# Last stage on whole fp32 operands, with tanh for gelu and gates, one product of slot keys, and selection from the bank

## The diff under test

- The operands of the last stage stay whole fp32: each turned row is copied once into xq, and one product replaces three. The tiles of the layers' operands give their space to the new ones.
- ScalarE normalises the first four rows; the statistics of a batch follow its addition directly.
- The router's two matrices are multiplied into the slot keys once (M). One product per batch of 128 rows gives both scores side by side; a row of ones in the query and log_rel in the keys add the bias.
- The largest eight are found and marked in the PSUM bank itself, and one operation (add, then minimum) leaves the chosen scores.
- Gelu and both sigmoids are written with tanh. GpSimd has only the row additions left.
- The last weighted sums are issued in pairs, and the second half's exponentials are turned two batches at a time.

```diff
...
+        KM = sb("KM", [128, 2 * SLOTS])
+        keys = KM[0:BOT, SLOTS:2 * SLOTS]
...
+        with ExitStack() as layers_only:
+            def operand(name, shape):
+                return layers_only.enter_context(nc.sbuf_tensor(name, shape, F32R))
+            xT = [operand(f"xT_{p}", [128, C, T]) for p in ("hi", "lo")]
+            W = {n: [operand(f"w{n}_{p}", [128, ITEM]) for p in ("hi", "lo")] for n in ("QA", "QB", "KV", "O")}
+        xq = sb("xq", [128, C, T])
+        expT = sb("expT", [128, T])
+        chosen = sb("chosen", [128, B, SLOTS])
+        picked = sb("picked", [128, B, SLOTS])
+        late_rows = sb("late_rows", [128, 4, D])
+        wrT = sb("wrT", [RDIM, BOT])
...
+        def tail_row(b):
+            buf, bank = row_of(b)
+            if b >= 4:
+                buf = late_rows[:, b - 4, :]
+            return buf, bank
+        def pair_scores(side):
+            return score_both[:].rearrange("p (b e n) -> p b e n", b=4, e=2)[:, :, side, :]
+        OUT_BANKS = [ring[3], ring[0], ring[1], ring[2], score[0], turned[0], turned[1], score[1]]
...
+            def row(b):
+                act.activation(tail_row(b)[0], xs[:, b, :], ACT.Identity, bias=rrms[:, b:b + 1],
+                               scale=rstd[:, b:b + 1]).then_inc(y_ready, 1)
+            def turned_row(b):
+                act.wait_ge(y_turned, 3 * B + b + 1)
+                act.activation(xq[:, :, b * S:(b + 1) * S], tail_row(b)[1][:].rearrange("p (c t) -> p c t", c=C),
+                               ACT.Copy).then_inc(y_hi, 1)
...
+            def slot_exp(b):
+                p = picked[:, b, :]
+                act.activation(p, p, ACT.Exp, bias=col[:, 10, b:b + 1], accum_out=col[:, 11, b:b + 1]).then_inc(tail_act, 1)
+                done(f"exp{b}")
...
+            out_of("vd", vd, ring[1][0:VB, 0:SLOTS], "vd")
+            out_of("rk", rk[:], ring[2][0:RDIM, 0:SLOTS], "rk")
+            out_of("wrT", wrT[:], ring[3][0:RDIM, 0:BOT], "wrT")
+            act.wait_ge(ones_ready, 1)
+            out_of("query0", query[0:BOT, halves(0)], ring[0][0:BOT, :], "qb0")
+            out_of("M", KM[0:BOT, 0:SLOTS], ring[2][0:BOT, 0:SLOTS], "M", scale=float(BOT) ** 0.5 * float(RDIM) ** -0.5)
+            out_of("gmat", gmat, ring[3][:], "gmat")
+            turned_row(6)
+            turned_row(7)
+            act.wait_ge(tail_dve, TD["msq"])
+            act.activation(col[:, 1, :], col[:, 0, :], ACT.Ln, bias=allones[:, 0:1]).then_inc(tail_act, 1)
+            done("log")
+            out_of("query1", query[0:BOT, halves(1)], ring[0][0:BOT, :], "qb1")
+            act.wait_ge(tail_dve, TD["amax0"])
+            for b in range(4):
+                slot_exp(b)
+            for u in range(2):
+                bottleneck(u)
+                hidden_tanh(u)
+            out_of("wT0", expT[:, halves(0)], turned[0][:], "turned0")
+            act.wait_ge(tail_dve, TD["halves"])
+            act.wait_ge(tail_pe, TP["learned"])
+            act.activation(col[:, 3, :], turned[0][:, 0:B], ACT.Tanh, bias=col[:, 2, 4:5], scale=0.25).then_inc(tail_act, 1)
+            done("tanh_l")
+            act.wait_ge(tail_dve, TD["amax1"])
+            slot_exp(4)
+            slot_exp(5)
+            act.wait_ge(tail_dve, TD["u3"])
+            act.activation(col[:, 8, :], col[:, 7, :], ACT.Tanh, bias=col[:, 2, 3:4], scale=0.5).then_inc(tail_act, 1)
+            done("tanh_g")
+            slot_exp(6)
+            slot_exp(7)
+            out_of("wT1a", expT[:, HALF:HALF + 2 * S], turned[1][:, 0:2 * S], "turned1a")
+            out_of("wT1b", expT[:, HALF + 2 * S:2 * HALF], score[1][:, 2 * S:4 * S], "turned1b")
...
+            pe.matmul(ring[2][0:RDIM, 0:SLOTS], wr[:], keys, start=True, stop=True).then_inc(tail_pe, 1)
+            pe.transpose(ring[3][0:RDIM, 0:BOT], wr[:], ident[0:BOT, 0:BOT]).then_inc(tail_pe, 1)
+            pe.wait_ge(raw_in[SLOT[TAIL_ITEM]], 16 * loads(TAIL_ITEM))
+            wq = raw[SLOT[TAIL_ITEM]][:, 0:C * BOT].rearrange("p (c d) -> p c d", c=C)
+            wu = raw[SLOT[TAIL_ITEM]][:, C * BOT:C * (BOT + 128)].rearrange("p (c d) -> p c d", c=C)
+            def queries(b, at):
                 for c in range(C):
-                    for p, (a, b) in enumerate(PARTS):
-                        mm = pe.matmul(bank[0:m, :], w[a][:, c, :], xT[b][:, c, u * HALF:(u + 1) * HALF],
...
+                    mm = pe.matmul(ring[0][0:BOT, at:at + 2 * S], wq[:, c, :], xq[:, c, b * S:(b + 2) * S],
+                                   start=(c == 0), stop=(c == C - 1))
                 mm.then_inc(tail_pe, 1)
...
+            def bottleneck(u):
+                for c in range(C):
+                    mm = pe.matmul(ring[1 + u][:], wu[:, c, :], xq[:, c, u * HALF:(u + 1) * HALF], start=(c == 0), stop=(c == C - 1))
+                mm.then_inc(tail_pe, 1)
+            def slot_scores(u):
                 pe.wait_ge(tail_act, TA[f"query{u}"])
...
+                for t in range(4):
+                    at = (4 * u + t) * S
+                    mm = pe.matmul(score_both[:, t * 2 * SLOTS:(t + 1) * 2 * SLOTS], query[0:BOT + 1, at:at + S], KM[0:BOT + 1, :],
+                                   start=True, stop=True)
+                mm.then_inc(tail_pe, 1)
+            def turn_exponentials(bank, batches):
+                for b in batches:
+                    mm = pe.transpose(bank[:, b % 4 * S:(b % 4 + 1) * S], picked[:, b, :], ident[:])
+                mm.then_inc(tail_pe, 1)
+            def weighted_sum(b):
+                pe.matmul(OUT_BANKS[b][:], expT[:, b * S:(b + 1) * S], gmat, start=True, stop=True).then_inc(tail_pe, 1)
+            pe.wait_ge(y_hi, 3 * B + 2)
+            queries(0, 0)
+            pe.wait_ge(y_hi, 3 * B + 4)
+            queries(2, 2 * S)
+            pe.wait_ge(tail_act, TA["wrT"])
+            pe.matmul(ring[2][0:BOT, 0:SLOTS], wrT[:], rk[:], start=True, stop=True).then_inc(tail_pe, 1)
             pe.matmul(ring[3][:], vd, wvu, start=True, stop=True).then_inc(tail_pe, 1)
             turn_rows(3, range(4, B))
...
+            pe.wait_ge(tail_act, TA["M"])
+            pe.wait_ge(y_hi, 3 * B + 6)
+            slot_scores(0)
+            pe.wait_ge(y_lo, 3 * B + 2)
+            queries(4, 0)
+            queries(6, 2 * S)
+            bottleneck(0)
             pe.wait_ge(tail_dve, TD["logsum"])
...
+            pe.matmul(turned[1][:, 0:1], allones[:], col[:, 2, 0:1], start=True, stop=True).then_inc(tail_pe, 1)
+            bottleneck(1)
+            pe.wait_ge(tail_dve, TD["selected0"])
+            slot_scores(1)
+            pe.wait_ge(tail_act, TA["exp3"])
+            turn_exponentials(turned[0], range(4))
+            pe.wait_ge(tail_act, TA["wT0"])
+            weighted_sum(0)
+            weighted_sum(1)
+            for u in range(2):
+                pe.wait_ge(tail_dve, TD[f"gelu{u}"])
                 for t in range(4):
...
+                    mm = pe.matmul(turned[0][:, 4 * u + t:4 * u + t + 1], rot[:, u, t * S:(t + 1) * S], tcols[:, 1:2], start=True, stop=True)
             mm.then_inc(tail_pe, 1)
...
+            weighted_sum(2)
+            weighted_sum(3)
+            pe.wait_ge(tail_dve, TD["mean"])
+            pe.wait_ge(tail_act, TA["exp5"])
+            turn_exponentials(turned[1], (4, 5))
+            pe.wait_ge(tail_act, TA["exp7"])
+            pe.wait_ge(tail_dve, TD["selected1"])
+            turn_exponentials(score[1], (6, 7))
+            pe.wait_ge(tail_act, TA["wT1a"])
+            pe.wait_ge(tail_dve, TD["selected1"])
+            weighted_sum(4)
+            weighted_sum(5)
...
+            def added_rows(b, count):
+                stats_of(b, count)
+                if b == 3:
                     variance(0)
+                elif b == 4:
+                    tail_roots(0)
+                    dve.scalar_tensor_tensor(rrms[:, 0:4], mv[:, 0:4, 0], -1.0, rstd[:, 0:4], ALU.mult, ALU.mult).then_inc(norm_ready, 1)
+            def tail_roots(h):
+                hs = slice(4 * h, 4 * h + 4)
+                dve.wait_ge(ln_sqrt, 6 + h + 1)
+                dve.reciprocal(rstd[:, hs], sd[:, hs]).then_inc(ln_step, 1)
...
+            def largest(u):
+                dve.wait_ge(tail_pe, TP[f"scores{u}"])
+                for t in range(4):
+                    dve.max(top[:, 4 * u + t, :], pair_scores(0)[:, t, :]).then_inc(tail_dve, 1)
+                    mark(f"max{4 * u + t}")
+            def selected(u):
+                half = slice(4 * u, 4 * u + 4)
+                dve.wait_ge(tail_dve, TD[f"max{4 * u + 3}"])
+                for t in range(4):
+                    dve.match_replace(chosen[:, 4 * u + t, :], top[:, 4 * u + t, :], pair_scores(0)[:, t, :], CHOSEN).then_inc(tail_dve, 1)
+                    mark(f"replace{4 * u + t}")
+                dve.wait_ge(tail_dve, len(names))
+                dve.scalar_tensor_tensor(picked[:, half, :], chosen[:, half, :], MASKED, pair_scores(1),
+                                         ALU.add, ALU.min).then_inc(tail_dve, 1)
```

(206 more changed lines are left out.)

155 lines of the change are left out of this document (25 added, 130 removed).

## What the kernel has to compute

```python
def _uncertainty(h, Wu1, bu1, Wu2, bu2):
    var = jnp.var(h, axis=-1)
    log_var = jnp.log1p(var)
    norm_var = log_var / (jnp.mean(log_var) + 1e-06)
    learned = (jax.nn.gelu(h @ Wu1.T + bu1) @ Wu2.T + bu2)[..., 0]
    return jnp.clip(norm_var * 0.5 + jax.nn.sigmoid(learned) * 2.5, 0.0, 5.0)
query = hidden_states @ Wq.T          # 512 -> 64
rq = query @ Wr.T                     # 64 -> 48
rk = aux_keys @ Wr.T                  # 128 slots
router_scores = jnp.einsum('bsr,nr->bsn', rq, rk) / np.sqrt(RDIM) + log_rel
top_scores, top_idx = jax.lax.top_k(router_scores, K)    # K = 8
...
```

## Baseline

| | before |
|---|---|
| median of 3 runs | 1639.47 us |
| the profiled execution | 1640.59 us |
| its span | 1638.3 us |
| TensorE busy | 1578.5 us (96%) |
| VectorE / ScalarE / GpSimd busy | 1161.1 / 833.0 / 648.0 us |
| mean granted TensorE clock | 0.985 |
| from 1582 to the end: TensorE busy | 43.4 of 57 us |
| from 1612 to 1639: granted clock | 0.69 |

### Its profile

One profiled execution on the slowest core, in us unless ns is written; L12 is line 12 of the kernel. 1 busy time (PEld: TensorE's weight loads), 2 busy tenths in 40 slices (PEclk: granted clock), 3 DMA queues, 4 the chain that ended last, 5 costly groups with the idle time before them and its releaser, 6 DMA issues.

```text
span 1638.3 us, 26353 instructions
## 1 busy us (share of the span) xinstructions
PE 1578.5 (96%) x8810; PEld 1362.3 (83%) x8810; DVE 1161.1 (71%) x2015; ACT 833.0 (51%) x2150; POOL 648.0 (40%) x435
## 2 busy tenths in 40 slices
PE   4899999999999998999999999999999999999987
PEld 3788888888888887887988898889888888889874
DVE  7778787788888888986556555655566556665677
ACT  5656566665756554425444444445444534453442
POOL 3434454444544435645242423333332323242423
PEclk9899999999999999999999999999999999999997
DMA  5101011010101002102111101010101011111001
GB/s 186 48 27 40 26 51 38 26 38 26 51 26 38 26 14 71 45 1 78 41 43 39 53 29 54 27 54 27 54 29 53 29 52 39 43 42 40 26 1 52
DMA packets 27142, 68.97 MB, mean 42 GB/s; under 512 B 4224, under 2 KB 9920, under 8 KB 27104
## 3 DMA queue, kind: packets, MB, share of 16 engines
q1 hardware_dynamic: 26816, 68.29, 12.4%
q10 hardware_dynamic: 288, 0.20, 0.0%
HBM read 66.37 MB, written 2.10 MB: 42 GB/s over the span
## 4 chain that ended last, share of the span: by engine, by line
PE 56%; DVE 3%; POOL 1%; ACT 1%; issue 0%; DVEq 0%
PE ring L942 21%; PE ring L969 11%; PE ring L957 11%; PE scores L997 2%; PE ring L1045 2%; PE turned L1025 2%; PE ring L1218 1%; PE scores L999 1%; PE ring L1047 1%; PE scores L1201 1%; PE turned L1201 1%; PE ring L1201 1%; PE ring L1300 0%; PE ring L1244 0%; POOL xs L1924 0%
## 5 line engine op out<-in xcount | busy, mean ns | idle before, releaser
L734 ACT ACTIVATE probs<-probs,nmax 128x128 f32<-128x128 f32 x512 | 199.6, 391 | 338.5 <-DVE nmax L1502 338.4
L969 PE MATMUL ring<-wO_hi,PVO 128*128 128x512 f32 x1024 | 327.1, 393 | 0.0
L1862 POOL TENSOR_TENSOR probs<-probs,rsum 128x512 f32<-128x512 f32 x128 | 133.4, 1042 | 471.4 <-DVE rsum L1512 428.7
L969 PEld LDWEIGHTS ring<-wO_hi,PVO 128*128 128x128 f32 x1024 | 193.1, 189 | 42.8
L1518 DVE TENSOR_TENSOR xs<-ring,xs 128x512 f32<-128x512 f32 x256 | 171.9, 686 | 64.0 <-PE ring L969 62.6
L969 PE MATMUL ring<-wO_lo,PVO 128*128 128x512 f32 x512 | 200.1, 391 | 0.0
L1857 POOL TENSOR_TENSOR rot<-rot,table 128x512 f32<-128x512 f32 x80 | 104.0, 1304 | 116.6 <-ACT rot L708 115.6
L957 PE MATMUL ring<-wKV_hi,cT_hi 128*128 128x256 f32 x512 | 148.6, 290 | 0.0
L957 PE MATMUL ring<-wKV_hi,cT_lo 128*128 128x256 f32 x512 | 144.8, 283 | 0.0
L957 PE MATMUL ring<-wKV_lo,cT_hi 128*128 128x256 f32 x512 | 144.7, 283 | 0.0
L997 PE MATMUL scores<-KT,QT_hi 128*128 128x256 f32 x512 | 129.4, 330 | 11.5 <-DVE QT_lo L1471 8.2
(11 more groups left out here) (266 smaller groups left out, 4191.5 us busy)
## 6 DMA issues: line engine op xcount, KB each, us to landing
raw<-in_stream SPq DMA_DIRECT2D x111, 512.0 KB, 3.3
xs<-in_x SPq DMA_DIRECT2D x2, 1024.0 KB, 9.0
table<-in_position_bias SPq DMA_DIRECT2D x32, 64.0 KB, 1.7
out<-xs SPq DMA_DIRECT2D x8, 256.0 KB, 2.1
rot<-in_ctx_t SPq DMA_DIRECT2D x1, 512.0 KB, 7.5
prod<-in_ctx_t SPq DMA_DIRECT2D x1, 512.0 KB, 8.3
neg<-in_ctx_t SPq DMA_DIRECT2D x1, 512.0 KB, 8.8
raw<-in_ctx_t SPq DMA_DIRECT2D x1, 512.0 KB, 9.3
```

The costliest lines, as they stand in the source:

```text
L734: ins = act.activation(p, p, ACT.Exp, bias=nmax[:, u, t:t + 1], accum_out=ssum[:, u, t:t + 1])
L969: mm = pe.matmul(bank[:], OT[a][:, h, b * S:(b + 1) * S], W["O"][e][:, h * D:(h + 1) * D], start=(h == 0 and k == 0), stop=(h == 1 and k = ...
L1862: pool.tensor_tensor(p, p, rsum[:, u, :].rearrange("p (b a) -> p b a", a=1).to_broadcast([128, 4, S]), ALU.mult).then_inc(p_ready, 1)
```

## A guess before measuring

TensorE in its two layers was taken to bound the kernel, with a dependent chain in the last stage, some 55 us. Savings of 3, 3.8, 4.6 and 1.6 us sum to 13 us: 1626.5 us, range 1619 to 1634.

## Measured

New time over old: 0.9932, so faster.

| | before | after |
|---|---|---|
| median | 1639.45 us (4 runs, 1639.39 to 1639.65) | 1629.10 us (4 runs, 1626.64 to 1633.37) |
| ratio to before | | 0.9932, 95% interval 0.9918 to 0.9945 |
| the profiled execution | 1640.59 us, span 1638.3 us | 1626.64 us, span 1624.8 us |
| TensorE / VectorE / GpSimd busy | 1578.5 / 1161.1 / 648.0 us | 1570.5 / 1147.3 / 638.1 us |

Between the medians the change is 10.4 us faster; the ratio of the runs puts it at 0.68%, or 11 us. The profiled execution is the fastest of the four, 2.5 us under the median, so its 13.5 us of shorter span show more than the change brings as a rule.

A forecast was written before the change was run, and what follows sets the result against it.

The forecast's parts named there:

- the change leaves the two layers alone: TensorE's two layers, said to bound the kernel: untouched by the change, so no time was forecast for them.
- Rows to the first projection: Start of last stage: earlier statistics and ScalarE normalising put the first projection at about 1587 instead of 1590.1; 3 us saved.
- First projection to the second half's search for the largest eight: Projections in the last stage: whole products, without remainders, GpSimd's steps and big reciprocals, need 21.5 us against 25.3; 3.8 us saved.
- The selection: Second half's largest eight to its maximum: 9.0 us becomes 4.4 without a reciprocal and with one combining step; 4.6 us saved.
- From there to the last addition: End, 10.6 us before: gate's steps leave the copy's path, pairs' weighted sums start sooner; 1.6 us saved.
- The feared clock: Last stage's whole products at low TensorE clock: 12 us net loss, about 1651 us; chance of any slower kernel 0.02.
- The tables: ScalarE in the last stage: tanh and exp may take turns on its tables, 1.3 us a load, so less gain.

## Afterwards

### Why the prediction held, and which steps of it missed

The time predicted was 1626.5 us, from a sum of 13 us in the last stage; measured were 1629.1 us. Two errors went opposite ways: the last stage gained 14.5 us, 1.5 us more than forecast, and the layers, which the prediction took as left alone, gave some 4 us back (14.5 less the 10.4 us between the medians). That the time came within 2.6 us of the forecast is in part luck.

**The step that failed: "the change leaves the two layers alone".** It changes no instruction of theirs, but gives their operands other addresses in SBUF, to lay the last stage's tiles over them, and the tiles behind move too. That alone, done to the kernel before, took it from 1639.5 to 1644.3 us (ratio 1.0023, interval 1.0014 to 1.0033). The output products (those with the weights wO) start 233 ns apart instead of 227, with 768 of them in the first layer: 768 x 6 ns = 4.6 us, where the trace shows seven of its eight iterations grow by 4.3 us together, all of them at full clock. Fourteen iterations of the second layer became 1.5 us shorter. The rest of the loss is not traced: how much of the layers stands at half clock differs between executions. With every operand back at its old address the changed kernel took 1625.9 us, 0.90% under the before beside it instead of 0.59% to 0.68%, and the same seven iterations took 514.9 us, where the kernel before took 514.8 us and the change 519.0 us. The diff had the move in plain view, and no term of the sum was made for it.

**The main cause of the gain: a shorter dependent chain in the last stage**, 53.5 us before and 39.1 us after from the last output product to the last addition, equal within 0.2 us in three profiles of it. The small excess over the forecast is spread over its parts:

- Rows to the first projection, forecast 3 us: 7.8 us became 3.6 us, so 4.2 us. Statistics behind each addition and normalising on ScalarE let TensorE turn four rows of 128 without a wait (1583.62 to 1585.38). Some 0.5 us of it is clock: where the kernel before, with operands moved, ran this part at full clock, it took 7.3 us.
- First projection to the second half's search for the largest eight, forecast 3.8 us: 25.3 became 22.6 us, so 2.7 us. This term was too large by 1.1 us. Whole products cost 3.63 us for four, 0.91 us each and not 0.87, and VectorE still had the gelu's cubic to end (1609.5) when the scores were there.
- The selection, from that search to the maximum of the chosen scores, forecast 4.6 us: 9.05 became 3.98 us, so 5.1 us. It is VectorE's alone, and before it held a reciprocal of 3.35 us and a wait of 0.88 us ahead of it.
- From there to the last addition, forecast 1.6 us: 11.3 became 8.9 us, so 2.4 us. The mechanism given, the gate's steps off the path and pairs that start sooner, was only a part of it: the last four weighted sums take 5.4 us on the chain of before, a stretch of 3.4 us at half clock among them, and 3.7 us after.

Within that, the reciprocals are the largest part that a run isolates: with two of them put back on VectorE around the second half's search, the last stage took 45.0 us and the kernel 1635.4 us, 5.3 us more than the change beside it (1630.1 us). Both were on the chain at full length, 3.26 and 3.25 us. That VectorE sets the pace there, and not TensorE, is thus shown; the shares of the other parts (one product for both scores, tanh, whole operands) were read from the traces and not run apart.

**The feared clock.** The strongest way to a slower kernel was TensorE at half clock through the last stage, 1651 us. The reverse came: the granted clock there rose from 0.80 to 1.00 (1584 us to the last addition). TensorE now works 34.5 of 39 us and waits 1.1 us at most; before, it worked 41.7 of 52 us, waited up to 2.5 us for one thing, and ran 13.7 us on end at 1.2 GHz. The two first weighted sums fell from 3.78 to 1.98 us. This was a gain that the sum had no term for. Its size is known in part. Over the kernel before and three forms of it that only re-allocate, the last stage took 53.5, 53.6, 52.7 and 52.6 us with 20.5, 17.1, 13.7 and 13.7 us of it at half clock. So 6.8 us of slow clock were worth about 0.9 us; the other 13.7 us hold at most 6.9 us more (an estimate: half of them), and no run shows how much. Even at that bound 6.7 us are left to the shorter chain, and the 5.1 us of the selection, in which TensorE has no part, are among them.

**The tables.** Tanh and exp taking turns were said to cost 1.3 us a load. There was no load between them in the whole last stage: one for the logarithm, one for exp, and tanh runs on the latter. The Trainium skill's page "ScalarE: Activation LUTs", section "Table sets: the hidden batching unit", puts exp and tanh into one set, and the trace agrees. The same section puts a load at about 2.7 us; here the load took 1.28 us, and from the end of the activation before it to the start of the next were 1.31 to 1.32 us, and the measurement decides.

**The spread.** The change's four executions lie within 6.7 us, the first three of before within 0.3 us. Nothing shows that the change causes that: beside later kernels the one before spread from 1638.9 to 1644.7 us over 16 runs, and the change with its operands at their old addresses over 4.6 us in four. The time goes with the mean granted clock, 1644.7 us at 0.982, 1643.3 us at 0.984 and 1638.9 to 1642.7 us at 0.986 to 0.987; of the change, 1626.6 us at 0.993 and 1633.4 us at 0.990. Two profiles of the change differ by 3.8 us ahead of the last stage, and by 10.2 us of half-clock stretches there.

### What to carry to other kernels

Price the addresses too: an edit that only re-allocates can cost a matmul-bound loop 0.2 to 0.4%, so compare the spacing of unchanged matmuls before and after, and keep the hot operands where they are when tiles are laid over them. A short last stage of dependent steps is worth as much per microsecond as a full loop: take the long single operations of a side engine off its path first. And time such a change by several executions, as one profile may be the luckiest of them.

### What the runs showed of the hardware that was not expected

- The spacing of back-to-back fp32r products depends on how the tiles are laid out in SBUF: 227 or 233 ns at 512 columns for the same instructions, 120 or 114 ns at 256 columns, and up to 236 ns at 512 columns for those that read xT, with xT alone moved. The Trainium skill's page "TensorE: Matmul & The Clock Gate", section "Step-by-step: what each phase is for", says that loading the next weights does not take read bandwidth from the running matmul; no run here tests that, and whether the few nanoseconds come from the moving operand, the stationary one or another engine's traffic, none separates.
- The effect has both signs. With xT and the weights moved, as in the change, seven iterations of the first layer took 4.3 us more and fourteen of the second 1.5 us less; with the weights alone moved 4.5 us more and 0.8 us less; with xT alone moved 2.5 and 2.8 us more.
- TensorE's clock stood at either 2.4 or 1.2 GHz, and two executions of one program had 20.5 and 30.7 us of the slower one ahead of the last stage.
